# Causal attention's scores as plain fp32 products of 16 rows in 32-row groups, and graph attention's elu in two VectorE passes, in a two-layer decoder

## The chip, the cores and the metric

One core of a Trainium2 chip runs the whole program in one launch. The metric is device time in microseconds (us) from the first to the last instruction with what the launch puts around it; the median of the runs counts. Engines are named PE (TensorE), ACT (ScalarE), DVE (VectorE), POOL (GpSimd) and SP (SyncE), as the profile does.

## The reference, cut to what matters

Two decoder layers with a layer norm behind each of six blocks, B = 4 batches of S = 256 tokens, width 256. The change touches two blocks. Graph attention (two layers per graph, 8 heads of 32) ends with bias and elu; causal attention has 16 heads of 16.

```python
def gat_layer(x, adj, W, a_self, a_neigh, b):
    feat = jnp.einsum('nf,hfo->hno', x, W)
    e = attn_self[:, :, None] + attn_neigh[:, None, :]
    e = jax.nn.leaky_relu(e, LRELU_ALPHA)
    e = e + MASK_VAL * (1.0 - adj)[None, :, :]
    alpha = jax.nn.softmax(e, axis=-1)
    out = jnp.einsum('hnm,hmo->hno', alpha, feat) + b[:, None, :]
    out = jnp.transpose(out, (1, 0, 2)).reshape(out.shape[1], -1)
    return jax.nn.elu(out)

# _L1_attn_ref: H = 256, NH = 16, HD = 16
q = q * cos + rotate_half(q) * sin
k = k * cos + rotate_half(k) * sin
scores = jnp.einsum('bhqd,bhkd->bhqk', q, k) / math.sqrt(HD)
scores = jnp.where(causal, -jnp.inf, scores)
attn = jax.nn.softmax(scores, axis=-1)
out = jnp.einsum('bhqk,bhkd->bhqd', attn, v)
```

The whole is: linear attention, graph attention, ternary SwiGLU, causal attention, latent attention, and a mixture of 8 experts with 2 chosen.

## The kernel before

Each engine's program is written out by hand, with semaphores between them; each engine has functions `stage_a` to `stage_e`, and every loop over `k` is a pipeline of steps: at step `k` an engine handles head `k` of its first operation, head `k - 1` of the next, and so on. Nothing but that order and the waits decides when something runs. PSUM has 8 banks of 512 columns; `claim(bank, (semaphore, value))` on PE (L353) makes PE wait until the bank's last user has let go, and notes what will release it next. Tokens are in 8 tiles T of 128 (two for each batch b); all activations stay in SBUF regions (A0, A1, RD, Q0, E1 and so on) that stages share.

**Graph attention (stage_b, L546, L1049, L1435, L1917).** 64 steps, one for each pair of layer, batch, group and head. Per head: PE adds edge terms (L508, L509), ACT applies the leaky relu (L1047), DVE masks it and takes the row minimum (L1451, two instructions of 256 columns), ACT takes the exponential (L1059), DVE inverts the sum (L1442), POOL divides (L1923, two passes of 256), PE transposes (L518) and DVE moves the bank (L1460). After every fourth head f = 0 to 15 PE mixes the values of four heads (`gat_mix`, L522, banks 4 to 7), and elu follows: DVE at step 10 + 4f takes max(y, 0) and min(y, 0) from the bank (L1469, L1470; b_m), ACT at 11 + 4f the exponential of the minimum (L1068; b_em), DVE at 12 + 4f joins (L1476; b_h), max(y, 0) + exp(min(y, 0)) - 1. Free PE steps carry `node_features` of the next layer (L464, FEATURE_STEPS) and `fold_queries` (L615, the table FOLDS: step, then weight half, product, part, bank), which make weights for latent attention.

**Causal attention (stage_d, L689, L1141, L1629, L1955).** A fast product in this kernel takes one PE instruction and operands rounded to fp32r, a shortened form; the result is exact enough only if what the rounding left off (the rest) is multiplied too. So per tile: PE projects queries and keys (`queries_keys`, L662), DVE rotates them (`rotate`, L1596, three parts: L1607, L1609, L1617), ACT writes rounded copies (`rounded`, L1123, two instructions of 512) and DVE their rests (`rest`, L1619, two instructions) into 64 slots a head: for a query (hi, hi, lo, lo), for a key (hi, lo, hi, lo), 16 each. One product over 64 rows then gives all four terms. PE transposes these 2048 columns in four pieces of four (`turn_heads`, L678, banks 6 and 7 in turn), ACT moves each piece (`move_heads`, L1135) to `qkt`. The 32 steps k of two heads (8 per batch b = k // 8, i = k % 8) run on: PE scores (L709, two heads side by side on rows 0 to 63 and 64 to 127, banks 0 to 2), DVE adds the causal mask and takes the minimum (L1650), ACT the exponential (L1184), DVE inverts sums (L1664), POOL divides (L1942), PE transposes (L719), DVE and ACT move one bank each (L1670, L1176), PE mixes values on alternate steps (L732), DVE moves the mix (L1676). In batches 0 to 2 the steps also carry the next two tiles: DVE rotates at i = 0 and 1, ACT rounds at i = 1 and 2, DVE takes rests at i = 2 and 3, PE turns two pieces a step at i = 3 to 6, ACT moves two banks a step at i = 4 to 7. POOL splits latent attention's weights after head 39 (L1956 to L1966).

In the views, a line that all of a helper's calls share is the helper's: L360 is every PE transpose, L976 every plain ACT copy.

## Time and profile before

| | us |
|---|---|
| median of 3 runs | 668.29 |
| lowest, highest | 667.4, 671.69 |
| the profiled execution's own time | 667.68 |
| its span, first to last instruction | 665.9 |
| busy PE, DVE, ACT, POOL | 598.5, 489.2, 396.6, 276.4 |

The span holds six stages one behind the other with some overlap: linear attention to about 40 us, graph attention to about 200, SwiGLU to about 247, causal attention's scores from 254.6 to 360, latent attention from about 366 to 519, experts to the end. Durations of PE instructions include a modelled tail, so a run of equal products is read from start to start. A share of busy time over the span says little here; the windows of one stage say what bounds it.

### The profile page before, as it was taken

What the parts mean: (1) busy time and instruction counts of PE and PEld (TensorE: products, weight loads), DVE (VectorE), ACT (ScalarE), POOL (GpSimd) and SP (SyncE); (2) the same over time, 40 slices, a digit from 0 to 9 for tenths busy, and PEclk for the clock granted to TensorE, in tenths of its full rate; (3) what the DMA queues carried; (4) which work ended last, traced back from release to release, by engine and by line L of the source; (5) the groups of instructions that cost most, each with busy time, mean ns of one, the idle gap of its engine ahead of it and who ended that gap; (6) DMA issues with size and microseconds to landing.
All of it is one profiled execution on the core that took longest, in us unless ns stands there. A gap on an engine that the chain in (4) does not pass through costs nothing.

```text
span 665.9 us, 13417 instructions
## 1 busy us (share of the span) xinstructions
PE 598.5 (90%) x4374; PEld 477.5 (72%) x4374; DVE 489.2 (73%) x1523; ACT 396.6 (60%) x1176; POOL 276.4 (42%) x468
## 2 busy tenths in 40 slices
PE   6998779999788997779878799999999999999994
PEld 2576557888666775556657677888777888888883
DVE  1788999878967767696887687878786675555556
ACT  1387677878825447987987554664655654333221
POOL 2526556656621103554874753443464223222002
PEclk9999789999979998998989899999999999999997
DMA  8700002530030013000000000000001111000001
GB/s 241 254 1 2 1 2 63 176 111 1 2 157 1 2 38 152 1 1 1 2 1 2 2 0 2 1 1 1 2 2 48 48 49 49 0 1 1 1 0 64
DMA packets 7690, 24.83 MB, mean 37 GB/s; under 512 B 2141, under 2 KB 3101, under 8 KB 7005
## 3 DMA queue, kind: packets, MB, share of 16 engines
q1 hardware_dynamic: 7621, 23.97, 11.3%
q8 instruction: 36, 0.59, 0.4%
q14 instruction: 33, 0.27, 0.1%
HBM read 22.92 MB, written 1.05 MB: 36 GB/s over the span
## 4 chain that ended last, share of the span: by engine, by line
PE 64%; DVE 17%; ACT 10%; issue 6%; POOL 2%; DMA 1%; DVEq 0%; POOLq 0%; SPq 0%; ACTq 0%
PE bank L913 12%; PE bank L360 10%; PE bank L926 6%; PE bank L840 4%; PE bank L800 3%; PE bank L816 3%; PE bank L856 3%; ACT A L1184 3%; DVE A L1451 2%; PE bank L401 2%; PE bank L585 2%; PE bank L530 2%; PE bank L667 2%; DVE A L1460 2%; DVE stat L1324 1%
## 5 line engine op out<-in xcount | busy, mean ns | idle before, releaser
L360 PE MATMUL bank<-ident,A 128*128 128x128 f32 x864 | 125.6, 284 | 24.1 <-POOL A L1923 13.2
L360 PEld LDWEIGHTS bank<-ident,A 128*128 128x128 f32 x864 | 100.4, 147 | 43.0 <-POOL A L1923 19.7
L1923 POOL TENSOR_SCALAR A<-A 128x256 f32<-128x256 f32 x128 | 83.6, 664 | 61.2 <-DVE A L1442 59.5
L1206 ACT ACTIVATE A<-bank,A 128x256 f32<-128x256 f32 x128 | 59.2, 474 | 52.2 <-DVE A L1704 52.2
L1942 POOL TENSOR_SCALAR A<-A 128x256 f32<-128x256 f32 x128 | 59.1, 478 | 70.7 <-DVE A L1698 70.5
L1942 POOL TENSOR_SCALAR A<-A,sum_d 128x128 f32<-128x128 f32 (+1 forms) x128 | 58.7, 476 | 52.9 <-DVE sum_d L1664 52.8
L913 PE MATMUL bank<-RF 128*128 128x512 f32 x288 | 67.7, 391 | 0.0
L1059 ACT ACTIVATE A<-A 128x256 f32<-128x256 f32 x128 | 63.8, 503 | 0.5 <-DVE A L1451 0.4
L913 PEld LDWEIGHTS bank<-RF 128*128 128x128 f32 x288 | 53.3, 188 | 10.6
L1792 DVE TENSOR_TENSOR A<-A,bank 128x512 f32<-128x512 f32 x32 | 21.9, 688 | 52.9 <-ACT A L1258 28.0
L1258 ACT ACTIVATE A<-bank 128x512 f32<-128x512 f32 x32 | 19.1, 600 | 69.7 <-PE bank L913 69.7
L1184 ACT ACTIVATE A<-A,nmin_d 128x128 f32<-128x128 f32 (+1 forms) x128 | 57.1, 459 | 4.2 <-DVE nmin_d L1650 4.2
L1047 ACT ACTIVATE A<-bank 128x512 f32<-128x512 f32 x64 | 38.0, 595 | 28.8 <-PE bank L509 22.4
L1451 DVE CUSTOM_DVE_ANT_0 A<-A 128x256 f32<-128x256 f32 x128 | 48.9, 419 | 0.2 <-issue 0.2
L1650 DVE CUSTOM_DVE_ANT_0 A<-bank,tri 128x128 f32<-128x128 f32 (+1 forms) x128 | 38.5, 353 | 11.9 <-ACT A L1184 7.7
L1878 POOL TENSOR_SCALAR veps<-mean_var 128x4 f32<-128x4 f32 (+1 forms) x13 | 3.8, 290 | 103.3 <-DVE mean_var L1327 61.8
L1704 DVE TENSOR_REDUCE A<-bank 128x2 f32<-128x512 f32 x64 | 42.7, 674 | 4.4 <-PE bank L816 4.3
L1460 DVE COPY A<-bank 128x512 f32<-128x512 f32 x64 | 43.9, 686 | 1.6 <-PE bank L360 1.5
L1950 POOL TENSOR_TENSOR RF<-MW,RF 128x1536 fp32r<-128x1536 f32 (+1 forms) x8 | 21.4, 2670 | 52.4 <-ACT RF L976 52.4
L1711 DVE COPY A<-bank 128x512 f32<-128x512 f32 x64 | 41.0, 683 | 1.1 <-PE bank L360 1.1
L508 PE MATMUL bank<-R,RA 104*128 104x256 f32 x128 | 40.1, 334 | 0.2 <-ACT A L1047 0.2
L926 PEld LDWEIGHTS bank<-RF,RG 128*128 128x128 f32 x288 | 36.0, 191 | 0.9
(185 smaller groups left out, 1471.3 us busy)
## 6 DMA issues: line engine op xcount, KB each, us to landing
MW<-moe_dram SPq DMA_DIRECT2D x8, 768.0 KB, 4.5
MW<-ffn_dram SPq DMA_DIRECT2D x3, 768.0 KB, 17.8
MW<-m_q_dram SPq DMA_DIRECT2D x2, 1024.0 KB, 8.4
MW<-m_o_dram SPq DMA_DIRECT2D x1, 2048.0 KB, 8.1
MW<-m_kcq_dram SPq DMA_DIRECT2D x2, 768.0 KB, 7.6
XT<-x_t_dram SPq DMA_DIRECT2D x2, 512.0 KB, 5.3
X<-x_dram SPq DMA_DIRECT2D x1, 1024.0 KB, 15.0
WEa<-c_sel_dram SPq DMA_DIRECT2D x1, 832.0 KB
```

What stands on the lines that cost most here:

```text
L360: return pe.transpose(dst, src, ident[:])
L913: last = pe.matmul(ps[:], w_[:, part, c, mc * P:(mc + 1) * P], x_[:, c, :], start=(i == 0), stop=(i == 5))
L926: last = pe.matmul(ps[:, (tt % 2) * D:(tt % 2 + 1) * D], g_[:, (2 * u + mc) % 4, tt * P:(tt + 1) * P], w_[:, 2, mc, :], start=(i == 0), st ...
L1059: last = act.activation(pb[:, n % 4, s * S:(s + 1) * S], eb[:, n % 2, s * S:(s + 1) * S], ACT.Exp, bias=nmax_b[:, n % 4, s:s + 1], scale=-1.0,
L1184: last = act.activation(pd[:, n % 6, o:o + w], ns_d[:, n % 3, o:o + w], ACT.Exp, bias=nmin_d[:, n % 6, s:s + 1], scale=-1.0, accum_out=sum ...
L1206: last = act.activation(pe_[:, n % 6, s * S:(s + 1) * S], bank[n % 3][:, s * S:(s + 1) * S], ACT.Exp, bias=nmax_e[:, n % 6, s:s + 1], accu ...
L1451: last = dve.tensor_tensor_reduce(eb[:, n % 2, s * S:(s + 1) * S], nl[:, n % 2, s * S:(s + 1) * S], mask[lp % 2][:, 2 * j + s, :], 1.0, BI ...
L1460: dve.tensor_copy(ptb[n // 4 % 2][:, n % 4, :], bank[2 + n % 2][:]).then_inc(b_ev, 1)
L1704: dve.tensor_reduce(nmax_e[:, n % 6, :], bank[n % 3][:].rearrange("p (s n) -> p s n", s=2), AX.X, ALU.max, negate=True).then_inc(e_max, 1)
L1711: dve.tensor_copy((pte1 if n // 4 % 2 else pte0)[:, n % 4, :], bank[3 + n % 2][:]).then_inc(e_ev, 1)
L1923: last = pool.tensor_scalar(w, w, sum_b[:, n % 4, s:s + 1], 1.0, ALU.mult, ALU.mult)
L1942: last = pool.tensor_scalar(w, w, sums[:, n % ring, s:s + 1], 1.0, ALU.mult, ALU.mult)
```

## The change

Causal attention: queries and keys are kept as they are after the rotation, 16 columns of every 32 written (`roped`), so that a transpose of 128 columns puts four heads on rows 0, 32, 64 and 96, 16 rows each. `turn_heads` has two pieces a tile in place of four, `move_heads` too, `rounded` and `rest` are gone. The score of a head is a plain fp32 product over 16 rows; the first query tile now computes 128 columns of keys and not 256. `qkt` lies in A0 as plain fp32.

Graph attention: elu is computed as max(y, exp(min(y, 0)) - 1). DVE takes the minimum at step 10 + 4f, ACT the exponential, POOL subtracts 1 (new, `negative_part`), and DVE at step 13 + 4f (f = 15: at step 72) reads the bank again and takes the maximum. The bank is released by b_h, not by b_m, and eight entries of FOLDS are two or three steps later: 43 and 44 become 46 and 47, and 47, 48 and 50 to 53 become 49, 50 and 52 to 55.

```diff
 FOLDS = ...
-         ... 43: (0, "c", 2, 4), 44: (0, "c", 3, 4),
-         47: (1, "g", 0, 4), 48: (1, "g", 1, 5), 50: (1, "b", 0, 5), ...
+         ... 46: (0, "c", 2, 4), 47: (0, "c", 3, 4),
+         49: (1, "g", 0, 4), 50: (1, "g", 1, 5), 52: (1, "b", 0, 5), ...
...
-        roped = carve(Q0, 1024, 2, 512)
-        rp = [carve(A0, 4096, 2048), carve(A0, 6144, 2048)] + [...]
+        roped = [carve(A0, 4096 + 1024 * T, 1024) if T < 2 else carve(A1, 5120 + 1024 * (T % 2), 1024) for T in range(TILES)]
...
-        qkt, atd, ptd = carve(RD, 0, 32, S), ...
+        qkt, atd, ptd = carve(A0, 0, 24, S), ...
...
             def gat_mix(f):
-                ps = claim(4 + 2 * g + j, (b_m, f + 1))
+                ps = claim(4 + 2 * g + j, (b_h, f + 1))
...
             def turn_heads(T, i):
                 if i == 0:
-                    pe.wait_ge(d_hi, T + 1)
-                    pe.wait_ge(d_lo, T + 1)
-                ps = claim(6 + i % 2, (d_qkt, 4 * T + i + 1))
-                at = 8 * (i % 2) + 4 * (i // 2)
+                    pe.wait_ge(d_rope, T + 1)
+                ps = claim(6 + i, (d_qkt, 2 * T + i + 1))
                 for c in range(4):
-                    last = transpose(ps[:, c * P:(c + 1) * P], rp[T][:, (at + c) * P:(at + c + 1) * P])
+                    at = (c // 2) * 512 + (2 * i + c % 2) * P
+                    last = transpose(ps[:, c * P:(c + 1) * P], roped[T][:, at:at + P])
...
-                            q = 64 * u
-                            last = pe.matmul(ps[u][:, s * S:(s + 1) * S], qkt[q:q + 64, c, s * P:(s + 1) * P],
-                                             qkt[q:q + 64, 8 + c, :], start=True, stop=True)
+                            r = 32 * ((h + u) % 4)
+                            last = pe.matmul(ps[u][:, s * S:s * S + (s + 1) * P], qkt[r:r + AD, c, s * P:(s + 1) * P],
+                                             qkt[r:r + AD, c + 2, 0:(s + 1) * P], start=True, stop=True)
...
                         if 3 <= i < 7:
-                            turn_heads(T + i // 5, 2 * ((i + 1) % 2))
-                            turn_heads(T + i // 5, 2 * ((i + 1) % 2) + 1)
+                            turn_heads(T + i // 5, (i + 1) % 2)
...
                         if i >= 4:
-                            move_heads(T + i // 6, 2 * (i % 2))
-                            move_heads(T + i // 6, 2 * (i % 2) + 1)
+                            move_heads(T + i // 6, i % 2)
...
-                        dve.tensor_scalar(g_v[:, j, :], ps, bias, 0.0, ALU.add, ALU.max)
-                        dve.tensor_scalar(g_m[:, j, :], ps, bias, 0.0, ALU.add, ALU.min).then_inc(b_m, 1)
+                        dve.tensor_scalar(g_m[:, j, :], bank[4 + 2 * g + j][:, 0:S], node_bias(lp, g), 0.0, ALU.add, ALU.min)\
+                           .then_inc(b_m, 1)
...
-                        dve.wait_ge(b_em, f + 1)
-                        dve.wait_ge(b_m, f + 1)
-                        dve.scalar_tensor_tensor(ht[lp % 2][:, g, j * S:(j + 1) * S], g_m[:, j, :], -1.0, g_v[:, j, :],
-                                                 ALU.add, ALU.add).then_inc(b_h, 1)
+                        dve.wait_ge(b_em1, f + 1)
+                        dve.scalar_tensor_tensor(ht[lp % 2][:, g, j * S:(j + 1) * S], bank[4 + 2 * g + j][:, 0:S],
+                                                 node_bias(lp, g), g_m[:, j, :], ALU.add, ALU.max).then_inc(b_h, 1)
...
-                dve.tensor_tensor(roped[:, T % 2, :], t1, t2, ALU.add).then_inc(d_rope, 1)
+                to = roped[T].rearrange("p (a h i) -> p a h i", a=2, h=AH)[:, :, :, 0:AD]
+                dve.tensor_tensor(to, heads(t1), heads(t2), ALU.add).then_inc(d_rope, 1)
...
+            def negative_part(f):
+                pool.wait_ge(b_em, f + 1)
+                pool.tensor_scalar(g_m[:, f % 2, :], g_m[:, f % 2, :], 1.0, None, ALU.subtract).then_inc(b_em1, 1)
...
+                if k >= 12 and k % 4 == 0:
+                    negative_part(k // 4 - 3)
```

What moves, engine by engine, in each engine's own order; a name is the tile written, then what is read, and the lines of the changed kernel are some numbers lower.

PE ahead of causal attention's first scores, before: pieces of 4 transposes (bank 6 and 7) for tiles 0 and 1, each tile followed by a projection of a later tile, then the scores (`RD` is qkt).

```order
L360 MATMUL bank6<-ident,A0 128x128 x4
L360 MATMUL bank7<-ident,A0 128x128 x4
L360 MATMUL bank6<-ident,A0 128x128 x4
L360 MATMUL bank7<-ident,A0 128x128 x4
L667 MATMUL bank3<-WA,XT 128x512 x2
L360 MATMUL bank6<-ident,A0 128x128 x4
L360 MATMUL bank7<-ident,A0 128x128 x4
L360 MATMUL bank6<-ident,A0 128x128 x4
L360 MATMUL bank7<-ident,A0 128x128 x4
L667 MATMUL bank4<-WA,XT 128x512 x2
L709 MATMUL bank0<-RD 128x256
```

The same place in the changed kernel (`A0` is qkt).

```order
L359 MATMUL bank6<-ident,A0 128x128 x4
L359 MATMUL bank7<-ident,A0 128x128 x4
L666 MATMUL bank3<-WA,XT 128x512 x2
L359 MATMUL bank6<-ident,A0 128x128 x4
L359 MATMUL bank7<-ident,A0 128x128 x4
L666 MATMUL bank4<-WA,XT 128x512 x2
L707 MATMUL bank0<-A0 128x128
L707 MATMUL bank1<-A0 128x128
L707 MATMUL bank0<-A0 128x256
```

Each tile has lost two of its four pieces, and so the second turn on either bank; the scores read A0, and their first piece has 128 columns.

ACT in steps 2 to 4 of causal attention, before: rounded copies (A1 from Q0), value copies (A1 from bank 6), a normalised tile (XT), the moved probabilities (E1), four exponentials, and two moved banks of heads (RD).

```order
L976 ACTIVATE A1<-Q0 128x16x32
L976 ACTIVATE A1<-Q0 128x32x16
L976 ACTIVATE A1<-bank6 128x2x4x16 x4
L976 ACTIVATE XT<-bank7 128x512
L976 ACTIVATE E1<-bank4 128x384
L1184 ACTIVATE A1,sum_d<-A1,nmin_d 128x128
L1184 ACTIVATE A1,sum_d<-A1,nmin_d 128x256
L1184 ACTIVATE A1,sum_d<-A1,nmin_d 128x128
L1184 ACTIVATE A1,sum_d<-A1,nmin_d 128x256
L976 ACTIVATE RD<-bank6 128x4x128
L976 ACTIVATE RD<-bank7 128x4x128
L976 ACTIVATE E1<-bank4 128x384
```

The same place in the changed kernel.

```order
L973 ACTIVATE A1<-bank6 128x2x4x16 x4
L973 ACTIVATE XT<-bank7 128x512
L973 ACTIVATE E1<-bank4 128x384
L1166 ACTIVATE A1,sum_d<-A1,nmin_d 128x128
L1166 ACTIVATE A1,sum_d<-A1,nmin_d 128x256
L1166 ACTIVATE A1,sum_d<-A1,nmin_d 128x128
L1166 ACTIVATE A1,sum_d<-A1,nmin_d 128x256
L973 ACTIVATE A0<-bank6 128x4x128
L973 ACTIVATE E1<-bank4 128x384
```

The two rounded copies are gone, and one of the two moved banks; the exponentials stand as they were.

POOL in graph attention, before: all divisions of heads (A1 to A1), two a head, with the inverse deviations of the norm between.

```order
L1878 TENSOR_SCALAR veps<-mean_var 128x4
L1879 TENSOR_TENSOR rstd<-veps,minus_half 128x4
L1923 TENSOR_SCALAR A1<-A1 128x256 x18
L1878 TENSOR_SCALAR veps<-mean_var 128x4
L1879 TENSOR_TENSOR rstd<-veps,minus_half 128x4
L1923 TENSOR_SCALAR A1<-A1 128x256 x102
```

The same place in the changed kernel.

```order
L1843 TENSOR_SCALAR veps<-mean_var 128x4
L1844 TENSOR_TENSOR rstd<-veps,minus_half 128x4
L1892 TENSOR_SCALAR A1<-A1 128x256 x18
L1843 TENSOR_SCALAR veps<-mean_var 128x4
L1844 TENSOR_TENSOR rstd<-veps,minus_half 128x4
L1892 TENSOR_SCALAR A1<-A1 128x256 x4
L1884 TENSOR_SCALAR A1<-A1 128x256
L1892 TENSOR_SCALAR A1<-A1 128x256 x8
L1884 TENSOR_SCALAR A1<-A1 128x256
```

From head 10 on, each fourth head's two divisions have the subtraction (L1884) behind them, and the next head's divisions stand behind that.

## Rows read from the trace of the kernel before

**Rows 1.** Windows: length, busy PE, PEld, DVE, ACT, POOL (instructions), clock, DMA share, GB/s.
```profile
...
43.00:117.00 74.00, 60.87 (x426) 45.69 (x428) 70.84 (x269) 55.52 (x176) 41.87 (x65) 0.91 0.07 17
117.00:160.00 43.00, 42.58 (x387) 36.39 (x388) 33.64 (x128) 34.74 (x108) 24.85 (x37) 1.00 0.37 109
160.00:196.00 36.00, 29.04 (x243) 23.80 (x243) 31.71 (x111) 23.46 (x75) 19.55 (x32) 0.91 0.08 30
255.80:281.80 26.00, 19.58 (x145) 14.63 (x149) 18.73 (x90) 24.09 (x88) 13.97 (x30) 0.93 0.00 1
281.80:311.70 29.90, 25.52 (x208) 18.50 (x204) 24.53 (x104) 24.49 (x90) 15.49 (x33) 0.94 0.01 2
311.70:337.70 26.00, 22.55 (x208) 16.58 (x200) 20.45 (x91) 24.09 (x89) 20.14 (x38) 1.00 0.01 2
337.70:365.00 27.30, 22.57 (x201) 17.98 (x200) 21.57 (x100) 21.26 (x81) 16.01 (x36) 0.94 0.01 2
```

**Rows 2.** Groups by line and form: operations that the edits remove, or like what they add.
```profile
...
L1923 POOL TENSOR_SCALAR A<-A 128x256 f32<-128x256 f32 x128 | 83.6, 664 | 61.2 <-DVE A L1442 59.5
...
L1942 POOL TENSOR_SCALAR A<-A 128x256 f32<-128x256 f32 x128 | 59.1, 478 | 70.7 <-DVE A L1698 70.5
...
L1625 DVE TENSOR_TENSOR A<-Q,A 128x512 f32<-128x512 f32 x16 | 10.4, 696 | 1.0 <-ACT A L976 1.0
...
L1469 DVE TENSOR_SCALAR A<-bank,gbias 128x256 f32<-128x256 f32 x16 | 7.6, 478 | 3.6 <-PE bank L530 3.5
...
L1476 DVE SCALAR_TENSOR_TENSOR A<-A 128x256 f32<-128x256 f32 x16 | 7.1, 442 | 0.5 <-ACT A L1068 0.5
...
```

**Rows 3.** Timeline (start us, us): ACT and DVE at the end of graph attention.
```profile
...
199.13 0.42 ACT L1068 ACTIVATE A<-A 128x256 f32<-128x256 f32 x1 [4.71 <-DVE A L1470]
...
199.58 0.43 DVE L1476 SCALAR_TENSOR_TENSOR A<-A 128x256 f32<-128x256 f32 x1 [0.49 <-ACT A L1068]
...
```

**Rows 4.** Timeline of PE ahead of causal attention's first scores.
```profile
...
246.48 1.09 PE L360 MATMUL bank<-ident,A 128*128 128x128 f32 x8
...
248.81 1.88 PE L667 MATMUL bank<-WA,XT 128*128 128x512 f32 x4
...
```

**Rows 5.** Timeline of ACT in three steps of causal attention.
```profile
...
271.37 1.09 ACT L976 ACTIVATE RD<-bank 128x512 fp32r<-128x512 f32 x2
272.32 0.51 ACT L976 ACTIVATE E<-bank 128x384 f32<-128x384 f32 x1
...
287.38 1.14 ACT L976 ACTIVATE A<-Q 128x512 fp32r<-128x512 f32 x2
...
350.93 0.40 ACT L1184 ACTIVATE A<-A,nmin_d 128x128 f32<-128x128 f32 x1
...
353.06 0.40 ACT L1184 ACTIVATE A<-A,nmin_d 128x128 f32<-128x128 f32 x1
```

**Rows 6.** Timeline of DVE, one rotation.
```profile
...
286.23 0.68 DVE L1607 TENSOR_TENSOR A<-bank,rope 128x512 f32<-128x512 f32 x1
...
287.61 0.69 DVE L1617 TENSOR_TENSOR Q<-A 128x512 f32<-128x512 f32 x1
...
```

**Rows 7.** Timeline of PE at full clock: values, scores, transposes.
```profile
...
350.39 0.86 PE L732 MATMUL bank<-E,A 128*32 128x256 f32 x16
351.17 0.50 PE L709 MATMUL bank<-RD 64*128 64x256 f32 x4
351.61 0.87 PE L360 MATMUL bank<-ident,A 128*128 128x128 f32 x6
...
```

**Rows 8.** Timeline of PE, latent attention's products of 64 weight columns.
```profile
...
425.04 1.95 PE L840 MATMUL bank<-A,KVR 128*64 128x256 f32 x16
...
```

**Rows 9.** Timeline of GpSimd in batch 2 of causal attention.
```profile
...
325.14 1.63 POOL L1942 TENSOR_SCALAR A<-A,sum_d 128x128 f32<-128x128 f32 x4 [0.23 <-DVE sum_d L1664]
...
328.66 1.64 POOL L1942 TENSOR_SCALAR A<-A,sum_d 128x128 f32<-128x128 f32 x4
...
342.40 1.89 POOL L1942 TENSOR_SCALAR A<-A,sum_d 128x128 f32<-128x128 f32 x4
```

67 lines of the change are left out of this document (20 added, 47 removed), and 6 rows, old and new, of the table FOLDS.

## The prediction

> **What bounds the kernel now.** I read the window sums first, because the change touches two stages only and each has its own limit. From 43 to 117 us (first half of graph attention) VectorE is busy 70.84 of 74 us while PE is busy 60.87: VectorE bounds it. From 117 to 160 PE is busy 42.58 of 43, so there nothing taken from VectorE counts. From 160 to 196 no engine is full (VectorE 31.71 of 36, PE 29.04) [rows 1]. Causal attention's steps run from 255.8 to 365, one batch of eight steps in each of the last four windows. Batches 0 to 2 are closest to ScalarE: 24.09 of 26.0, 24.49 of 29.9 (PE 25.52, VectorE 24.53) and 24.09 of 26.0; in batch 3, which has no rotations left to do, no engine is over 22.57 of 27.3 [rows 1]. The reader should see that batch 1 has three engines near 25 us of work in 29.9: taking one down does not take 29.9 down by as much.
>
> Then the timelines, to see what a step is made of. A step without head moves takes ScalarE 2.13 us (350.93 to 353.06); the two moved banks of a step with them add 0.95 (271.37 to 272.32), the pair of rounded copies of one tile 1.14 [rows 5].
>
> **Graph attention's elu.** Removed per group of four heads: one 478 ns pass from PSUM (maximum) and the 442 ns join; added: one join that reads PSUM. Rows have no such form there; a two-input VectorE pass over 256 columns is bounded by 442 ns from SBUF and 478 from PSUM [rows 2], and I take 478 since it reads PSUM. Net 0.478 + 0.442 - 0.478 = 0.44 us per group, 16 groups, 7.1 us of VectorE. Only groups 0 to 7 fall in the VectorE-bound window: 8 x 0.44 = 3.5 us gained. Ends: 0 (if another engine binds as soon as VectorE shortens; PE has 13 us of room there, so unlikely) and 7.1. In 117 to 160 I take nothing (PE), in 160 to 196 nothing.
>
> GpSimd gets 16 passes of 128x256 (the minus one). The same form takes it 664 ns beside graph attention's VectorE work and 478 beside latent attention's [rows 2]; I take 664: 10.6 us on an engine busy 41.87 of 74, 24.85 of 43 and 19.55 of 36 [rows 1], so hidden in the steady steps. Behind each on GpSimd is the next head's division, and behind that PE's transposes of it; that head comes 0.66 us late, once in four heads, on steps of about 2 us with a slack of one step. Not hidden is the last group: now exponential at 199.13, join at 199.58 [rows 3]. After: the exponential starts one VectorE pass (0.40 to 0.48) earlier, GpSimd's 0.66 stands between, and the join takes 0.48 instead of 0.43: +0.3 us. PE's gat_mix banks are now released by the join, three VectorE steps later than by the minimum; the eight fold steps that stood too close behind now stand two or three steps later. Node features at PE's step 42 (bank 7) and the first output transposes at step 57 wait one VectorE step longer: I allow 0 to 1 us, take 0.3. Graph attention: -3.5 + 0.3 + 0.3 = -2.9.
>
> **Ahead of the first scores.** Now one tile's 16 transposes take 246.48 to 248.81, 2.33 us, since two banks turn over through ScalarE; two tiles, 4.66. After, 8 transposes per tile need only two banks and no turnover; from 6 in 0.87 us [rows 7], of which some 0.2 is the modelled tail, 8 take 0.11 each, 0.9: two tiles 1.8. So PE comes to the first scores 2.9 us sooner [rows 4]. VectorE's rotation of tile 2 and four normalising passes and ScalarE's table load stand there too; I take 2.4 (ends 1.0 and 2.9).
>
> **The scores on PE.** A plain fp32 product of 512 columns is two instructions; four of them take 1.88 us with a tail of about 0.16, 0.43 each, 0.86 us a product [rows 4]. So 128 columns are 0.215 us and 256 are 0.43: a head alone 0.645, a pair one after the other 1.29. Now a pair is four single instructions of 256 columns in 0.50 with the tail: two run at a time, on rows 0 to 63 and 64 to 127 [rows 7]. If two plain fp32 products on different 32-row groups also run at a time, a pair is 0.645 + tail, that is 0.21 more than now (0.50 less 0.07 of start, 0.43). The trace has no plain fp32 product in row groups. What it has: 8 plain products of 256 columns, in two column groups, take 1.95 (one by one 8 x 0.43 = 3.4), so two at a time [rows 8]; four heads' values, 256 and 128 columns in four column groups, 0.86 (one by one 2.6) [rows 7]. By both neighbours groups run together, and I take 0.21, ends 0.21 and 0.86. Over 32 pairs +6.8 us on PE; against it 64 transposes fewer, 64 x 0.11 = 7.0. PE's load stays as it is, but shifts: per batch 0 to 2 it loses 16 x 0.11 = 1.8 and gains 1.7; batch 3 gains 1.7 with nothing off.
>
> The Trainium skill ("TensorE: Matmul & The Clock Gate", Part 3: Packing small matmuls) says that a weight load overlaps running products only when its row group differs, and that products start strictly in program order. If both instructions of a plain product stand together, that rule makes a staircase: the second head's first instruction waits for the first head's second. By it a pair would take 0.86 rather than 0.645, the rival below; the 1.95 us above fit 8 slots of 0.215 and a tail better than 9 [rows 8].
>
> **ScalarE and VectorE in the steps.** Gone per batch 0 to 2: four moved banks (1.9 us) and two rounded pairs (2.3) on ScalarE, two rests of 2 x 0.70 on VectorE (2.8) [rows 2, 5]. The rotation (from 286.23, last part 287.61 + 0.69 = 2.07 us) keeps its three parts; its last writes 16 of every 32 columns, which I cost at nothing [rows 6]. What is late next, step by step:
> - batch 0: ScalarE 24.1 less 4.2; step 0 stays at its rotation, step 3 at its value copies, the last step goes to PE (values, next projection). Steps 1, 2 and 4 to 6 gain about 0.9, 0.6 and 3 x 0.4; step 7 gives 0.2 back: -2.5.
> - batch 1: steps 0 and 1 are rotations on VectorE, 3 value copies, 4 the context rotation, 7 PE's projections. Steps 2, 5 and 6 gain 0.5 each, 0 and 7 lose about 0.15 each: -1.2.
> - batch 2: as batch 1, but GpSimd runs almost without a gap from 325.14 to 344.29 (division of a step, then a quarter of the weight split, 3.52 us from 325.14 to 328.66) and each later step needs its division [rows 9]. That chain stands and starts only when heads 38 and 39 are ready: -0.6.
> - batch 3: PE +0.21 in eight steps, half of it where PE is late: +0.8.
> Steps: -3.5, where ScalarE alone would have allowed -12.6. Ends: +1 and -9. Later stages are the same work and start earlier; their weights have long landed.
>
> **Sum.** -2.9 - 2.4 - 3.5 = -8.8 on the profiled execution's 667.68 (span 665.9): 658.9. The median of the runs is 668.29, 0.6 above; I put 659.0, -1.4%.
>
> **Rivals.** (a) Staircase: +0.21 a pair more, 6.8 us on PE, about half of it beside ScalarE: 662.5. For it: the order of instructions; against it: rows 8. (b) Row groups don't overlap for plain fp32: a pair 1.29, 0.86 more than now, 27.5 us over 32 pairs, less 7.0. Per batch PE would be busy 19.6 + 5.1, 25.5 + 5.1, 22.6 + 5.1 and 22.6 + 6.9 = 112.4 us in windows that are 109.2 long now; with half of the 19 us in which PE now waits kept, 122: +13 in the steps. With -2.4 + 0.9 ahead and -2.9 in graph attention: 676. It is slower than before from about 0.55 us added per pair on. For it: nothing here shows plain fp32 in row groups; against: single-instruction products in 64-row groups overlap [rows 7]. (c) The time is lost to rings: three score banks, six probability slots, GpSimd's chain of batch 2; steps gain nothing and graph attention half: 668 - 2.4 - 1.5 = 664.3. For it: three engines at 25 of 29.9 [rows 1]. (d) Steps come down to ScalarE and PE together: another -4: 655. (e) PE's clock: at half speed for a part of batches 0, 1 and 3 (0.93, 0.94, 0.94), full in batch 2 [rows 1]; a shift of these stretches is worth up to 2 us either way and is in the range.
>
> **Chances.** Forecast 0.55, (a) 0.10, (b) 0.09, (c) 0.16, (d) 0.10. A change of 1% (6.7 us) is about what a measurement of this kernel tells from none. Faster by over 1% (below 661.6): the forecast but for a tenth, (d), a third of (a): 0.63. Slower by over 1% (above 675): half of (b) and a little: 0.07. The rest, 0.30, is within 1%. Range 650 to 669: it holds the forecast, (a), (c), (d); (b) is left out.
>
> **What would show it.** Right: four-row groups of scores with 8 instructions per pair in about 0.72 us, pairs starting together; 8 transposes per tile without a wait; batch windows of about 23.5, 28.7, 25.4 and 28.1 us; VectorE 3.5 us shorter to step 41 of graph attention; the first scores some 5 us sooner on the clock. Wrong: scores of 1.3 us a pair, PE waiting on GpSimd's subtraction or for the bank of node features, ScalarE still at 3.09 in steps 4 to 6.

## The result: 666.9 us, within 1% of before

Over 20 runs of each kernel the changed one has a median of 666.93 us (659.66 to 671.91), the one before 668.06 (667.26 to 671.75). The ratio is 0.9937, with a 95% interval of 0.9915 to 0.9959. This ratio, like those below, compares only the runs within 1.5% of the fastest of their kernel, which leaves out eight of the changed kernel's 20, while the two medians of all runs are only 0.2% apart. The forecast was 659.0: the change brings something, but less than half of what was forecast. In a later set (e4 below) the same kernel has 664.2 and a ratio of 0.9944 (0.9919 to 0.9969).

What stands out is the spread. Of the kernel before, 15 of 20 runs lie between 667.3 and 668.5. The changed kernel's lie at a few separate values, and these go with the granted clock of TensorE averaged over the run: 659.7 at 0.969, 662.8 to 664.7 at about 0.964, 665.7 to 668.2 at 0.962, 669.8 to 671.9 at 0.954 or 0.955. At 0.969, the clock that the kernel before has most often in the later sets, one run of the 20 and two more in e4 (659.4 and 659.5) come within 0.7 us of the forecast. The profiled execution is the second longest of the 20, 671.86 us with a span of 670.0, so it shows the loss at its largest.

The window sums of the changed kernel, in the columns of [rows 1] and cut at its own batch bounds:

```profile
43.00:117.00 74.00, 60.38 (x423) 46.05 (x422) 69.36 (x261) 55.09 (x174) 46.94 (x70) 0.91 0.07 16
117.00:160.00 43.00, 42.59 (x385) 36.13 (x386) 33.97 (x131) 36.27 (x113) 29.59 (x45) 1.00 0.35 110
160.00:196.00 36.00, 30.74 (x278) 24.86 (x276) 29.86 (x103) 24.45 (x75) 22.74 (x35) 1.00 0.19 75
248.90:275.30 26.40, 23.57 (x164) 16.33 (x168) 16.32 (x86) 20.48 (x81) 12.23 (x30) 0.81 0.09 37
275.30:310.20 34.90, 31.81 (x224) 21.12 (x220) 22.56 (x100) 20.46 (x82) 14.52 (x35) 0.80 0.01 1
310.20:335.00 24.80, 23.89 (x224) 16.62 (x216) 18.74 (x87) 20.16 (x82) 16.20 (x33) 1.00 0.01 2
335.00:367.70 32.70, 29.50 (x220) 22.18 (x220) 21.87 (x100) 21.48 (x80) 17.09 (x38) 0.79 0.01 2
```

Read the work first: ScalarE's share of the first three batches fell from 24.1, 24.5 and 24.1 to 20.5, 20.5 and 20.2 us [rows 1], near the forecast of 4.2 less in each. Then read the clock: 0.81, 0.80 and 0.79 where before it was 0.93, 0.94 and 0.94. Half clock for a part p of a window gives 1 - p/2, so these three hold 10.0 + 14.0 + 13.7 = 37.7 us at 1.2 GHz against 10.5 before (to about 0.3, since the clocks are rounded). The four batches take 118.8 us where they took 108.8 (from first to last exponential; the last window of [rows 1] runs 0.3 past it). Only the third, at full clock in both, is shorter: 24.8 against 26.0.

From the two traces the rest follows. Graph attention ends (its last join) at 195.95 instead of 200.01, though its own start is 0.5 us later (first masking pass at 41.81, before at 41.35). The first score products start at 247.29 instead of 254.61, so 3.3 us more were won ahead of them. By the first exponential of causal attention the lead is 6.9 us; the batches lose 10 and what follows them 1.1, and the span ends 4.1 us longer.

**The pair of heads.** TensorE's timeline of the changed kernel at full clock, for [rows 7]:

```profile
264.38 1.31 PE L359 MATMUL bank<-ident,A 128*128 128x128 f32 x10
265.62 0.92 PE L707 MATMUL bank<-A 16*128 16x128 f32 x8
266.48 1.56 PE L359 MATMUL bank<-ident,A 128*128 128x128 f32 x10
```

The eight instructions of a pair hold TensorE from 265.62 to 266.48. Over the pairs whose follower was ready, start to next start is 0.855 us, where it was 0.43 (351.17 to 351.61 in [rows 7]). A pair costs 0.42 more, not 0.21. In the trace the instructions start two by two, 0.006 us apart.

**The end of graph attention**, ScalarE, GpSimd and VectorE, for [rows 3]:

```profile
193.56 0.48 DVE L1449 TENSOR_SCALAR A<-bank,gbias 128x256 f32<-128x256 f32 x1 [2.30 <-PE bank L529]
194.08 0.42 ACT L1065 ACTIVATE A<-A 128x256 f32<-128x256 f32 x1 [4.33 <-DVE A L1449]
194.58 0.85 POOL L1884 TENSOR_SCALAR A<-A 128x256 f32<-128x256 f32 x1 [3.90 <-ACT A L1065]
195.47 0.48 DVE L1455 SCALAR_TENSOR_TENSOR A<-bank,gbias,A 128x256 f32<-128x256 f32 x1 [1.43 <-POOL A L1884]
```

The group rows of the two new operations:

```profile
L1884 POOL TENSOR_SCALAR A<-A 128x256 f32<-128x256 f32 x16 | 14.2, 888 | 6.7 <-ACT A L1065 6.7
L1455 DVE SCALAR_TENSOR_TENSOR A<-bank,gbias,A 128x256 f32<-128x256 f32 x16 | 7.6, 473 | 1.4 <-POOL A L1884 1.4
```

The join from PSUM is 473 ns, as costed (478). GpSimd's subtraction is 888 ns and not 664, but it stands where nobody waits long for it, except at the very end.

### The profile page after: what moved, and what is told of

The parts are those of the page before. It is cut to its first block, busy times and chain, and to the rows that moved or that the text cites. A ratio compares the mean times of both kernels' runs of the same rounds, so it can differ in the third digit from the quotient of the medians.

```text
span 670.0 us, 13473 instructions
## 1 busy us (share of the span) xinstructions
PE 613.1 (91%) x4438; PEld 483.2 (72%) x4438; DVE 475.9 (71%) x1491; ACT 380.7 (57%) x1144; POOL 284.2 (42%) x484
## 4 chain that ended last, share of the span: by engine, by line
PE 69%; DVE 15%; ACT 7%; issue 6%; POOL 2%; DMA 1%; DVEq 0%; POOLq 0%; SPq 0%; ACTq 0%
PE bank L910 12%; PE bank L359 11%; PE bank L923 6%; PE bank L837 4%; PE bank L707 3%; PE bank L797 3%; PE bank L813 3%; PE bank L853 3%; PE bank L666 2%; DVE A L1433 2%; PE bank L400 2%; ACT A L1166 2%; PE bank L529 2%; PE bank L584 2%; ACT A L1185 2%
## 5 line engine op out<-in xcount | busy, mean ns | idle before, releaser
L359 PE MATMUL bank<-ident,A 128*128 128x128 f32 x800 | 119.2, 287 | 17.7 <-POOL A L1892 11.3
L359 PEld LDWEIGHTS bank<-ident,A 128*128 128x128 f32 x800 | 94.6, 148 | 38.9 <-POOL A L1892 17.9
L1185 ACT ACTIVATE A<-bank,A 128x256 f32<-128x256 f32 x128 | 59.0, 473 | 51.8 <-DVE A L1669 51.8
L1915 POOL TENSOR_SCALAR A<-A,sum_d 128x128 f32<-128x128 f32 (+1 forms) x128 | 53.2, 436 | 66.1 <-DVE sum_d L1631 65.7
L973 ACT ACTIVATE A<-bank 128x512 f32<-128x512 f32 (+3 forms) x58 | 25.9, 476 | 33.3 <-PE bank L400 19.5
L707 PE MATMUL bank<-A 16*128 16x128 f32 (+1 forms) x256 | 34.4, 392 | 8.8 <-DVE nmin_d L1617 8.7
```

The lines of the kernel that those rows point to most:

```text
L359: return pe.transpose(dst, src, ident[:])
L707: last = pe.matmul(ps[u][:, s * S:s * S + (s + 1) * P], qkt[r:r + AD, c, s * P:(s + 1) * P], qkt[r:r + AD, c + 2, 0:(s + 1) * P], start=Tr ...
L1185: last = act.activation(pe_[:, n % 6, s * S:(s + 1) * S], bank[n % 3][:, s * S:(s + 1) * S], ACT.Exp, bias=nmax_e[:, n % 6, s:s + 1], accu ...
L1915: last = pool.tensor_scalar(w, w, sums[:, n % ring, s:s + 1], 1.0, ALU.mult, ALU.mult)
```

## The experiments

Theory C, at the outset: the instructions cost what was predicted, and half clock in causal attention eats the gain. Against it stood W (the waits or the pair's price), E (graph attention brings it all), and later P (the pair's price). Ratios are to runs of the kernel before on the same chip; e1 to e8 ran on one chip, e9 to e12 on a second, e13 to e15 on a third. e7, e10, e11, e12 and e15 are single runs.

### One part at a time: e1, e2, e3 and the changed kernel again, e4

e1 has the changed kernel's causal attention and the old elu and folds. e2 has the reverse. e3 is the kernel before with the later folds only (all eight, of which the cut shows five):

```diff
-... 43: (0, "c", 2, 4), 44: (0, "c", 3, 4), 47: (1, "g", 0, 4), 48: (1, "g", 1, 5), 50: (1, "b", 0, 5), ...
+... 46: (0, "c", 2, 4), 47: (0, "c", 3, 4), 49: (1, "g", 0, 4), 50: (1, "g", 1, 5), 52: (1, "b", 0, 5), ...
```

> The causal scores alone (plain fp32 products of 16 rows, no rounded parts or rests); elu and the order of the folded weights as before the change. Theory C (instruction costs as predicted, but TensorE is granted half clock for longer in causal attention, which eats most of the gain): granted clock of the stretch from the first scores to the end of causal attention about 0.80 to 0.87 against 0.89 to 0.90 before, half-clock pieces of 10 us or more there, time about 667 us (between 663 and 671), and in any run in which the clock of the whole span is 0.969 as before, 662 to 664. Rival W (the waits, not the clock: the score products or the moved rotation cost more than they save): the same clock as before, and time 668 or more. Rival E (graph attention's edit, not this one, brings whatever was won): 668 us at any clock.

> The elu in two VectorE passes with GpSimd's subtraction, and the later folds; causal attention as before. Theory C: the gain stands at the end of graph attention only, where its output is ready about 4 us sooner, and the time is 664 to 666 us (ratio 0.994 to 0.997), with causal attention's clock as before (near 0.90). If the end of graph attention is hidden by the waits behind it, 668 us. The on-record sum had 2.9 us for this part.

> Only the table of folds is changed (five later by 2 to 3 steps). Theory C has no stake: 668 us within 1. If the 4 us at the end of graph attention came of the folds (steps 43 to 48 shortened where the folds stood) and not of the elu, this alone gives graph attention's output 2 to 4 us sooner and 664 to 666 us.

> The changed kernel again, for a second profile of it. Theory C: its time goes with the granted clock of the stretch from 249 to 368 us: near 660 us if causal attention has about as much half clock as before (10 us), near 667 to 672 with 25 to 38 us of it. Rival W: about the same time whatever the clock.

| kernel | median us | ratio (95%) | end of graph attention | first exponential | four batches | half clock in causal attention, us |
|---|---|---|---|---|---|---|
| before | | 1 | 200.01 | 255.82 | 108.8 | 10.5 |
| e1 causal part alone | 668.34 | 1.0027 (1.0007 to 1.0047) | 199.57 | 253.02 | 112.8 | 20.2 |
| e2 elu and folds | 661.98 | 0.9925 (0.9897 to 0.9954) | 195.70 | 251.04 | 107.4 | 10.1 |
| e3 folds alone | 665.96 | 0.9985 (0.9974 to 0.9996) | 198.30 | 254.11 | 110.5 | 17.0 |
| e4 changed kernel | 664.2 | 0.9944 (0.9919 to 0.9969) | 196.58 | 249.57 | 108.9 | 13.7 |

(The four columns at the right are those of the profiled execution; the last is worked out from the windows' clock.)

The windows of e1 show where its loss is:

```profile
253.00:279.90 26.90, 24.08 (x164) 16.83 (x168) 16.31 (x86) 20.52 (x81) 12.21 (x30) 0.81 0.09 35
279.90:313.20 33.30, 30.20 (x224) 20.44 (x220) 22.58 (x100) 20.45 (x82) 13.56 (x33) 0.85 0.01 1
313.20:338.00 24.80, 23.90 (x224) 16.63 (x216) 18.77 (x87) 20.15 (x82) 17.19 (x36) 1.00 0.01 2
338.00:365.80 27.80, 23.52 (x220) 17.80 (x220) 21.63 (x100) 20.90 (x79) 17.09 (x38) 1.00 0.01 2
```

The second batch takes 33.3 us at a clock of 0.85. The same instructions take 28.5 in e4, at 1.00:

```profile
276.60:305.10 28.50, 25.40 (x224) 17.35 (x220) 22.46 (x100) 20.48 (x82) 13.60 (x33) 1.00 0.01 2
```

The two kernels have the same causal part, so the 4.8 us are the clock's. But e1 corrects theory C in one place too: the last batch, at full clock, takes 27.8, longer than before (26.9, with 3.3 us of half clock in it).

By the medians the elu and its folds give 0.75%, more than their share of the forecast (2.9 us of 667.7 is 0.4%); the causal part alone gives nothing or costs 0.3%. Rival E is right about e1 and e2, though not about why. Part of e2's lead is clock: at the same mean clock as the kernel before, its runs are about 3.6 us ahead (664.0 and 664.9 at 0.972, against 667.8 to 668.4), and four of its seven have 0.974, which that kernel never had in this set. (The mean doesn't say where the half clock lies: the kernel before is no faster at 0.972 than at 0.969.) Theory C missed e2 by 2 us (664 to 666 expected). Of e1 it had the time and the stretches of 10 us, but the clock from the first scores to the end of causal attention is 0.91 in e1 and 0.95 before, not 0.80 to 0.87 and 0.89 to 0.90, and no run of e1 came to 0.969 (0.966 at most), so its 662 to 664 there stayed untried. e4 lies between its two bounds, 13.7 us of half clock and 664.2 us. Of the 4.3 us that graph attention ends sooner in e2, the folds alone bring 1.7. The elu without the later folds was not tried: the fold at step 43 asks for a bank that the elu of an earlier group, in its new form, gives back only behind it.

### Rows, columns and order of the score products: e5, e6, e7, e8

e5 sets the heads' pad rows to zero and multiplies over 32 rows; e6 takes 256 key columns for both query tiles; e7 turns the two loops round; e8 adds a dummy product over all 128 rows per pair, and claims the pair's bank ahead of that.

```diff
 e5
-                                             qkt[r:r + AD, c + 2, 0:(s + 1) * P], start=True, stop=True)
+                                             qkt[r:r + 32, c + 2, 0:(s + 1) * P], start=True, stop=True)
 e6
-                                             qkt[r:r + AD, c + 2, 0:(s + 1) * P], start=True, stop=True)
+                                             qkt[r:r + AD, c + 2, :], start=True, stop=True)
 e7
-                    for s in range(2):
-                        for u in range(2):
+                    for u in range(2):
+                        for s in range(2):
 e8
+                        ps = claim(3 + n % 2, moved(d_evd, d_eva, n))
+                        if n % 2 == 0:
+                            ...
+                                pe.matmul(ps[:, 384:512], ones[:], block_mask[:, 0:P], start=True, stop=True)
                         pe.wait_ge(d_norm, n + 1)
-                        ps = claim(3 + n % 2, moved(d_evd, d_eva, n))
```

> The changed kernel with the heads' pad rows set to zero by GpSimd and every score product over 32 rows of the array instead of 16 (same products, same columns, twice the rows at work). Theory C1 (half clock comes of the score products lighting few rows): shorter half-clock pieces in causal attention, 10 to 14 us of them in place of the 20 to 37, and a time of 659 to 662. Theory C2 (half clock comes of TensorE being busy without a gap at this place, whatever rows its products use): as the changed kernel, 664 us and the same spread. If 32 rows cost more than 16 per product, a pair of heads goes above 0.65 us and the time above 668.

> The changed kernel, but the first query tile's scores again over all 256 key columns (a third more score columns, as before the change; those beyond the diagonal aren't used). A pair of heads takes 0.21 us more, 64 pairs. Theory C2: steps bound by ScalarE at full clock stay 2.60, those bound by TensorE grow by 0.2, +4 to +6 us in all: about 669. Theory C1 with columns instead of rows: clock better, 660 to 664.

> The changed kernel with the two heads of a pair one after the other on TensorE instead of interleaved between row groups. If the interleaving is what makes a pair 0.65 us (128 and 256 columns of two heads beside each other), a pair goes to about 1.0 to 1.3 us and the time rises by 0.35 to 0.6 x 50 pairs that TensorE bounds, 15 to 30 us: 680 to 695. If the hardware overlaps nothing and the changed kernel already ran them apart, no change: 664.

> The changed kernel with one more plain fp32 product of 128x128 over all 128 rows per pair of heads, into columns that nothing reads (64 added, 0.2 to 0.4 us each). Theory C1 (few rows at work bring half clock): half clock in causal attention back to about 10 us and the time at or below 664 although TensorE has 14 to 20 us more work. Theory C2: TensorE busier, half-clock stretches as long or longer, time 670 to 680.

Measured: e5 662.4 us (ratio 0.992, 0.9896 to 0.9944), e6 670.41 (1.0061, 1.0035 to 1.0087), e7 668.7 (one run), e8 664.87 (0.9974, 0.9954 to 0.9994). The first batch of each, in that order:

```profile
249.30:275.60 26.30, 23.52 (x162) 16.26 (x166) 16.29 (x86) 20.40 (x80) 12.10 (x30) 0.81 0.09 36
```
```profile
249.70:277.00 27.30, 25.25 (x164) 17.71 (x168) 16.30 (x86) 20.32 (x81) 12.52 (x31) 0.81 0.08 31
```
```profile
248.60:275.40 26.80, 24.52 (x172) 17.57 (x176) 16.48 (x86) 20.34 (x80) 12.48 (x31) 0.81 0.09 35
```

(e5, e6 and e8.) Clock 0.81 again, 10 us at half, in each. Neither twice the rows nor more columns nor a little more work changes it: C1, as put there, falls for the first batch. Behind it C1 stays open. Over the whole of causal attention e5 and e6 have about 17 us of half clock and e8 has 13.7, as e4 has, and e8 takes 664.9 us with 32 products more. That is near what C1 expected of its time (664 or less) and not what C2 did (670 to 680). 32 rows cost what 16 do (a pair is 0.855 in both). 64 products over 256 columns instead of 128 add 0.21 to the pair (1.063), as expected, and 1.2 points to the ratio of e4.

e7 was expected to tell interleaving from its absence, and its expectation missed. With the first head's two products wholly ahead of the second's in the program, the pair still takes 0.86:

```profile
323.35 0.93 PE L707 MATMUL bank<-A 16*128 16x128 f32 x8
324.21 1.31 PE L359 MATMUL bank<-ident,A 128*128 128x128 f32 x10
```

The trace has the instructions starting two by two, 0.013 us apart, four of 128 columns and then four of 256, so both heads' 128-column ones stand ahead of any 256-column one. So the second head's first product starts before the first head's last, although it comes later in the program.

### The price of the pair: e9 to e12 and e15

e9 leaves out a third of the score columns, so that the pair costs what the forecast had. e10 puts both products in one row group (the second head is left out, the first computed twice). e11 issues every pair's scores twice; e15 does the same in the kernel before. e12 has the 256-column products first.

```diff
 e9
-                            last = pe.matmul(ps[u][:, s * S:s * S + (s + 1) * P], ...
-                                             qkt[r:r + AD, c + 2, 0:(s + 1) * P], ...
+                            last = pe.matmul(ps[u][:, s * S:s * S + P], ...
+                                             qkt[r:r + AD, c + 2, 0:P], ...
 e10
-                            r = 32 * ((h + u) % 4)
+                            r = 32 * (h % 4)
 e11, e15
-                    for s in range(2):
+                    for again, s in ((1, 0), (1, 1), (0, 0), (0, 1)):
 e12
-                    for s in range(2):
+                    for s in (1, 0):
```

> The changed kernel with the second query tile's scores over the first 128 key columns only (a third of the score columns is left out, and the outputs of those rows with them), so that a pair of heads takes about 0.64 us on TensorE, the price that the prediction had, in place of the 0.855 measured. Theory P (the price of the pair on TensorE is what ate the gain in causal attention): 3 to 5 us less than the changed kernel, 659 to 661 at the median, the four batches together 104 to 106 us against 109 to 119, and, if half clock at the start of causal attention comes with a busier TensorE, 3.4 to 6.8 us of it there instead of 10.2. Theory C2 (clock alone, price without effect): 664 us and 10.2 us of half clock in the first batch.

> The changed kernel with both products of a pair in the same 32-row group (the pair's second head is left out, the first one is computed twice). If the two heads run beside each other only because their row groups differ, the pair goes from 0.855 to 1.29 plus the same fixed part, 1.3 to 1.5 us, and the kernel to 675 or more. If a plain fp32 product of 16 rows overlaps its neighbour anyway, or never does, 0.855 and 664.

> The changed kernel with each pair's score products issued twice in a row, for the price of the pair alone. If 0.21 of the 0.855 us is paid once per change between score products and others (a weight load that nothing hides at either end), the second issue adds 0.64 to 0.66 us. If it is paid inside every pair (the heads' instructions in steps behind each other), it adds 0.85.

> The changed kernel with the 256-column products of a pair ahead of its 128-column ones. If the fixed part is a weight load in the open, whose length doesn't depend on columns, the pair stays at 0.85 and the time at 664; if a load hides only behind a product of 256 columns or more, the order matters and the pair goes to 0.75 or to 0.95.

> The kernel before with each pair's four score products issued twice in a row. If the 0.43 us of the old pair is 0.21 of products and 0.22 of the fixed part seen in the new one (one-pass products at half the time per column that the prediction took), the second issue adds 0.21 and a double pair is 0.65. If it is all products, as the prediction had it, it adds 0.43: 0.86.

TensorE's timelines of e9, e10, e11 and e15, one pair and what follows it; the pair's hold on TensorE is the difference of the two starts:

```profile
311.73 0.71 PE L707 MATMUL bank<-A 16*128 16x128 f32 x8 [0.90 <-DVE nmin_d L1617]
312.37 0.91 PE L673 MATMUL bank<-WA,XT 128*128 128x256 f32 x3
```
```profile
331.92 1.57 PE L707 MATMUL bank<-A 16*128 16x128 f32 x8
333.42 1.31 PE L359 MATMUL bank<-ident,A 128*128 128x128 f32 x10
```
```profile
325.69 1.58 PE L707 MATMUL bank<-A 16*128 16x128 f32 x16
327.20 0.88 PE L359 MATMUL bank<-ident,A 128*128 128x128 f32 x6
```
```profile
323.23 0.74 PE L709 MATMUL bank<-RD 64*128 64x256 f32 x8
323.90 1.75 PE L360 MATMUL bank<-ident,A 128*128 128x128 f32 x14
```

- e11: twice the products take 1.51, once 0.855, so the second set adds 0.655. The pair is 0.65 of products and 0.2 paid once.
- e10: 1.50 is twice 0.65 plus the same 0.2. So the heads do run beside each other, and because they lie in different row groups. e10 takes 691.4 us.
- e15: the double old pair takes 0.67, the single one 0.43. So the old pair was 0.24 of products and the same 0.2. This is the error in the forecast of the pair: it read 0.43 as 2 x 0.215 of products and added the new columns to a start of nothing. The kernel as a whole doesn't notice the doubling (668.28 us): the old scores had that room on TensorE.
- e12: the pair is 0.852, the order plays no part; 659.13 us (one run, at 0.969). That the 0.2 is a weight load in the open, as the expectations of e11 and e12 had it, fits all five but is not shown by itself.
- e9: the pair is 0.64 as wanted, yet the median is 666.7 us (0.9954, 0.9924 to 0.9985), and theory P falls as stated: seven runs out of twelve, at a clock of 0.955 or 0.951, have 666.3 to 667.2. TensorE had less to do and was granted no more clock: 0.80 and 0.84 in the first two batches, 23.9 us at half in all, more than in e4 (13.7). This speaks against a fuller TensorE as what brings half clock, with the reserve that e9 ran on another chip than e4. (Its waits for VectorE, as the next part shows, are longer: 2.38 and 2.58 us where the changed kernel has 2.17 and 2.19.) But P is not without truth. At the same mean clock of 0.955 e9 has 666.3 to 667.2 where the changed kernel has 669.8 to 670.2, while near 0.969 the two are together (659.2 and 659.4 to 659.7). The pair's price costs some 3 us where there is much half clock, and next to nothing where there is little.

### Where half clock begins: e13 and e14

What did TensorE do before each fall? Its longest waits in causal attention (1.5 us and more for VectorE's results) stand at the same three places, before or after the change: ahead of pairs 2, 14 and 26, counted from 0. That is so in 13 profiles (before, after, e1 to e9, e12, e15). Of these 39 waits, 33 have a half-clock stretch that begins beside them or within 3 us of their end, and one stretch (in e6, at 350.5) begins elsewhere between the first scores and the last batch's end. In e8, e9 and e12 the first stretch begins within 0.2 us of the start of the wait ahead of pair 2, not at its end; a shorter wait, of 0.8 to 0.9 us, ends about 1 us before it. The first such wait, with a shorter one ahead of it, before and after:

```profile
255.94 0.50 PE L709 MATMUL bank<-RD 64*128 64x256 f32 x4 [0.82 <-DVE nmin_d L1650]
259.04 0.50 PE L709 MATMUL bank<-RD 64*128 64x256 f32 x4 [2.60 <-DVE nmin_d L1650]
```
```profile
249.03 0.92 PE L707 MATMUL bank<-A 16*128 16x128 f32 x8 [0.82 <-DVE nmin_d L1617]
252.13 0.76 PE L707 MATMUL bank<-A 16*128 16x128 f32 x3 [2.17 <-DVE nmin_d L1617]
```

VectorE rotates the next tile there (249.36 to 251.35 in the changed kernel) before it looks at the scores. e13 fills these waits in the changed kernel with products that nothing reads, e14 does it in e2:

```diff
-                    ps = [claim((2 * m + u) % 3, (d_max, 2 * m + u + 1)) for u in range(2)]
+                    ps = [claim(2 * m % 3, (d_max, 2 * m + 1))]
+                    for _ in range({1: 3, 2: 9, 14: 9, 26: 7}.get(m, 0)):
+                        pe.matmul(ps[0][:, 0:P], ones[:], block_mask[:, 0:P], start=True, stop=True)
+                    ps.append(claim((2 * m + 1) % 3, (d_max, 2 * m + 2)))
```

> The changed kernel with dummy products (128x128 over all rows, results overwritten) on TensorE where it waits longest for VectorE in causal attention: 3 ahead of pair 1, 9 ahead of pairs 2 and 14, 7 ahead of pair 26, each set a little shorter than the wait (0.82, 2.18, 2.19, 1.74 us). Theory G (TensorE falls to half clock after these waits, and stays there longer or shorter): the half-clock stretches that begin at 247 to 256, 291 to 300 and 332 to 340 us are gone or shorter, causal attention has 0 to 7 us of half clock instead of 20 to 37, and the median comes to 652 to 659. If half clock has another cause (the kind of products, the chip's state), nothing changes: 664 and the same spread.

> The graph attention edit with the old causal scores, and the same dummy products in the waits (3, 11, 11 and 7 of them, the waits being 0.83, 2.6, 2.65 and 1.74 us). Theory G: the 10 to 14 us of half clock in causal attention go, worth 0.2 to 0.35 us each there: 658 to 661 against 662. If the new scores are worth having at full clock, e13 is ahead of this by 3 us or more; if their price on TensorE eats their gain even then, the two are within 2 us.

e13: 656.37 us (655.83 to 661.31, 6 runs), ratio 0.9833 (0.9805 to 0.9861). e14: 660.23 us (6 runs), 0.9884 (0.985 to 0.9917). Both are what theory G expected, and e13 is 3.9 us ahead of e14, so the new scores are worth having at full clock. The fillers do not work every time: one run of e13 has a mean clock of 0.972, not 0.979 or more, and takes 661.3, and two of e14 have 0.974, not 0.982, and take 662.6 and 664.2. TensorE at the start of causal attention in e13 (L704 are the dummy products):

```profile
247.72 0.92 PE L710 MATMUL bank<-A 16*128 16x128 f32 x8
248.57 0.94 PE L704 MATMUL bank<-block_mask,ones 128*128 128x128 f32 x6
249.44 0.92 PE L710 MATMUL bank<-A 16*128 16x128 f32 x8
250.29 2.27 PE L704 MATMUL bank<-block_mask,ones 128*128 128x128 f32 x18
252.50 0.92 PE L710 MATMUL bank<-A 16*128 16x128 f32 x8
```

and its four batches, then those of e14:

```profile
249.30:272.00 22.70, 21.93 (x184) 15.77 (x187) 16.53 (x88) 20.16 (x81) 12.15 (x30) 1.00 0.11 43
272.00:300.30 28.30, 27.30 (x238) 19.28 (x234) 22.39 (x100) 20.27 (x81) 13.41 (x33) 1.00 0.01 2
300.30:325.10 24.80, 23.90 (x224) 16.65 (x216) 18.70 (x87) 20.18 (x81) 17.15 (x36) 1.00 0.01 1
325.10:352.90 27.80, 25.15 (x234) 19.39 (x234) 21.67 (x100) 20.88 (x79) 17.01 (x38) 1.00 0.01 2
```
```profile
251.40:277.30 25.90, 20.87 (x168) 16.09 (x170) 18.62 (x90) 24.00 (x88) 14.02 (x30) 1.00 0.00 1
277.30:305.60 28.30, 26.41 (x230) 19.82 (x226) 24.50 (x104) 24.10 (x90) 15.57 (x33) 1.00 0.01 2
305.60:331.60 26.00, 22.59 (x208) 16.57 (x200) 20.50 (x91) 24.05 (x90) 20.17 (x38) 1.00 0.01 2
331.60:357.50 25.90, 22.14 (x206) 17.83 (x206) 21.50 (x100) 20.64 (x79) 16.09 (x36) 1.00 0.01 2
```

Full clock in all eight, in the profiled execution of each. Now both kinds of causal attention stand side by side with the clock out of the way: 103.6 us for the new, 106.1 for the old, batch by batch -3.2, 0, -1.2 and +1.9. And half clock has its price: the changed kernel's profile lost 118.8 - 103.6 = 15.2 us to 37.7 us of it, 0.40 each; the kernel before 108.8 - 106.1 = 2.7 us to 10.5, 0.26 each. The other profiles give 0.39 for the changed kernel (e4) and 0.13 for the old scores (e2). So a microsecond at half clock costs more in the new kernel. That TensorE has less spare time there, 98.3 us busy of 103.6 in e13 against 92.0 of 106.1 in e14 (fillers included), fits but was not tried by itself.

The Trainium skill ("TensorE: Matmul & The Clock Gate", Part 1: The HAM clock gate) says that the clock follows how busy TensorE has lately been, between 1.2 and 2.4 GHz. e13 agrees, with 0.81, 0.80 and 0.79 turned into 1.00 by products that compute nothing.

Two things speak against waits as the whole cause. The first is that half clock goes on where TensorE has no gap. The second stretch of the changed kernel's profile:

```profile
294.71:308.37 13.66, 13.66 (x59) 8.89 (x57) 4.84 (x27) 5.70 (x22) 3.89 (x10) 0.50 0.01 1
```

The second is e10 and e11, where products of 16 rows fill much of TensorE's time. Its waits are shorter (0.8 to 1.6 us at the same places), yet half clock is longer: single stretches of 14 to 17 us. A stretch still begins beside each of these waits or within 2.2 us of its end, but three more begin where TensorE had no gap over 0.2 us in the 6 us before (361.7 and 371.9 in e10, 363.1 in e11). The one in e6 is of this kind too. The fillers of e13 use all 128 rows, so they take away the wait and add rows at work at once; the two were not tried apart. e8 has only this against rows alone: its full-row products, put elsewhere than in the waits, left the first batch's 10.2 us as they were.

## Why the forecast was wrong

- **Graph attention** (forecast -2.9): the last join stands 4.1 us sooner in the changed kernel, 4.3 in e2, but part of that is clock. Up to step 41, where VectorE was to give 3.5 us, e2 and e4 give about 1.5 and the profiled run of the changed kernel nothing (93.95 us from the stage's first exponential to step 41's, 93.80 before, 92.3 and 92.2 in e2 and e4). TensorE had 10.2 us of half clock there in e2 and e4, 13.7 in the other two; e3, with the old elu and 10.2 too, has 93.7. What was costed at nothing gave more: 1.7 us came from the later folds (e3), which shorten step 43 from 2.6 to 1.8 us and step 44 from 3.8 to 3.0. And from the last head's masking pass to the last join it is 14.0 us instead of 16.2, by luck: the kernel before had 6.8 us of half clock near there (0.91 in its window from 160 to 196, 1.00 in the changed kernel's), and with as much of it e4 takes 17.0. From the first masking pass to the last join it is 158.7 us before and 154.1 in the changed kernel's profile; with as much half clock as before (20.5 us) the new elu has 155.6 (e6) and 156.9 (e7). So the edit is worth 1.8 to 3.1 us. The forecast of the sum nearly holds, its parts do not: the VectorE-bound half gave less than half of its 3.5 us, and the folds made up for it. The price of GpSimd's pass was too low (888 ns for 664), without effect until the last group.
- **Ahead of the first scores** (-2.4): from the last join to the first score 51.3 us for 54.6, so 3.3, of which 0.5 comes with the elu (54.1 in e2) and 2.8 with this part (51.8 in e1). Right; the eight transposes of a tile run without a wait, 0.93 us for the 0.9 forecast:

```profile
241.95 1.09 PE L359 MATMUL bank<-ident,A 128*128 128x128 f32 x8
242.88 1.88 PE L666 MATMUL bank<-WA,XT 128*128 128x512 f32 x4
```

- **ScalarE and VectorE in the steps**: right in work (ScalarE 3.6 to 4.0 us less a batch, forecast 4.2) and, at full clock, nearly in time: 22.7, 28.3, 24.8 and 27.8 in e13 against the forecast's 23.5, 28.7, 25.4 and 28.1. Those were counted from windows that hold half clock; with both kernels at full clock (e13 and e14) the batches gain 2.5 us in all, forecast 3.5.
- **The scores on PE** (0.645 a pair, +0.21): this term was mis-sized, 0.855 and +0.42. The step that failed is "four single instructions of 256 columns in 0.50 ... two run at a time", read as columns throughout, when 0.2 of it is paid once (e15). The 0.21 a pair over the forecast, 6.8 us on TensorE, was mostly covered at full clock: the second batch has 0 for the forecast's -1.2 and the last +1.9 for +0.8, the others are better than forecast. Rival (a) gave the right price, 0.86, for a reason that e7 and e11 refute: the Trainium skill's rule of the order of starts, from Part 3 as the prediction cites it, does not hold for these row groups (e7), and doubling a pair adds 0.655, not 0.855. Rival (b) is refuted by e10.
- **The clock, rival (e)**: this is the step that failed and that decided. The forecast says of the half-clock stretches that "a shift of these stretches is worth up to 2 us either way and is in the range", a figure without a working, and the sum leaves it out. It asked where the stretches lie and not whether the change makes them longer. They grew from 10.5 to 37.7 us in the profiled run (13.7 in e4), at about 0.40 us each instead of 0.26: 15.2 us instead of 2.7, in e4 5.3. That takes 3 to 12 us from a gain that is about 8 us at equal clock (1.8 to 3.1 in graph attention, 3.3 ahead of the scores, 2.5 in the batches). The runs agree: at a mean clock of 0.969 the changed kernel has 659.4 to 659.7 (three runs) and the kernel before 666.3 to 668.8.

What stays open: how long a stretch of half clock lasts once it has begun. Behind the same wait ahead of pair 14 it is 14 us in the changed kernel's profile and none in e4's; beside pair 2 it is 10.2 us with the new scores in every profile but e11's (13.7) and those with the waits filled, and 3.4 to 6.8 with the old ones. e5, e6, e8 and e9 did not find what sets it, and how much the narrow products do beside the waits (e10, e11) is open too. So that half clock took the gain is shown, by the profiles and by e13 and e14; what makes it begin and last is shown only in part.

## What to carry to other kernels

When a change takes load from one engine and leaves TensorE nearly full, look at TensorE's waits of a microsecond or two before counting the gain: half clock behind them can cost more than it did. A few products that nothing reads, put where TensorE waits anyway, can be worth more than the change (here the ratio went from 0.9944 in e4 to 0.9833 in e13). Price a short group of products by issuing it twice, since a part of what the trace shows for it is paid once per group and doesn't grow with the columns. Take a change apart: here one half brought 5.4 us, and the other, alone, nothing. And set the clocks side by side before a difference of a few microseconds in one stage is put down to an edit: 2.2 us of graph attention's gain in the profile came of a stretch of half clock that one execution had and the other did not.

## What the runs showed of the hardware

- Waits of TensorE of 1.5 to 2.7 us were mostly followed by half clock (33 of 39), and it stayed there for up to 14 us although its rows show it busy without a break (13.66 of 13.66 us in the second stretch). Filling the waits kept it at full clock in 3 of 3 places with new and with old scores, in one profile of each.
- Products of 16 rows in different row groups ran beside each other even when all of one group's came first in the program (0.861 us against 0.855 interleaved, 1.50 in one group).
- A pair of 16 rows costs what one of 32 costs, and a group of score products between products over all rows pays 0.2 us once, with one-pass and with plain fp32 products alike.
- GpSimd's subtraction over 128x256 took 888 ns in the mean in graph attention, its division of the same shape there 657, and a division of that shape 483 in a later stage.
